# Projections of a transformer layer: the next tile normalised after the second item, attention loads spread over four tiles, router and weight pieces one step later

### Which function is being tuned?

```python
def _layernorm(x, g, b, eps=1e-05):
    mu = x.mean(-1, keepdims=True)
    var = ((x - mu) ** 2).mean(-1, keepdims=True)
    return (x - mu) * jax.lax.rsqrt(var + eps) * g + b

def _block_sparse_self_attn(x, ...):
    q, k, v = jnp.split(x @ qkv_w.T, 3, axis=-1)
    ...
    block_repr = k.reshape(B, nb, BLOCK, D).mean(axis=2)
    r = jax.nn.relu(block_repr @ r_w1.T + r_b1) @ r_w2.T + r_b2
    keep0 = jax.nn.sigmoid(r[0, :, 0]) > 0.5
    ...   # blocks kept, causal mask, softmax(scores) @ v
    return out @ sa_out_w.T + sa_out_b

x = _layernorm(tgt, n1_g, n1_b)
tgt = tgt + _block_sparse_self_attn(x, ...)
x = _layernorm(tgt, n2_g, n2_b)
tgt = tgt + _mha_cross(x, memory, ...)
x = _layernorm(tgt, n3_g, n3_b)
ff = jax.nn.relu(x @ ff_w1.T + ff_b1) @ ff_w2.T + ff_b2
return tgt + ff
```

### What was edited?

It changes the order of work in the projections and leaves the arithmetic as it is. The normalising of the next tile (`settle`) stands after the second item instead of after half of them. The weight pieces are loaded after items 0 and 1 of a tile, and split after half of the items, not at its start. The router's steps come one tile later, its own loads after tile 0, and the small loads behind the second tile of the context. The 14 loads for two turns of the self-attention, issued together after the first item of tile 11, are issued one in three items from there on.

```diff
     def order(self, i, new_pieces, measure, item, settle, turn, router, beside):
         half = len(items) // 2
         router((i, 0))
-        if i < 6:
-            new_pieces([self.AHEAD + 2 * i, self.AHEAD + 2 * i + 1])
         if self.CTX <= i + 1 < self.ALL:
             measure(i + 1)
         for q in range(half):
             item(i, q)
             beside(i, q)
+            if q == 1 and self.CTX <= i + 1 < self.ALL:
+                settle(i + 1)
         router((i, 1))
-        if self.CTX <= i + 1 < self.ALL:
-            settle(i + 1)
+        if i < 6:
+            new_pieces([self.AHEAD + 2 * i, self.AHEAD + 2 * i + 1])
         for q in range(half, len(items)):
...
     # Projections.sync
             load_piece(c)
+        for u in range(KC, self.AHEAD):
+            load_piece(u)
+        load_x(1)
         for dst, src in (... gb, v_bias, *self.smalls):
             sp.dma_start(dst, src).then_inc(self.small_loaded, 16)
-        for u in range(KC, self.AHEAD):
-            load_piece(u)
-        load_x(1)
-        self.router.sync(sp)
         for i in range(self.ALL):
             if i + 2 < self.ALL:
                 load_x(i + 2)
-            if i < 6:
-                load_piece(self.AHEAD + 2 * i)
-                load_piece(self.AHEAD + 2 * i + 1)
             for q in range(len(self.items(i))):
                 store_item(i, q)
+                if q < 2 and i < 6:
+                    load_piece(self.AHEAD + 2 * i + q)
                 beside(i, q)
+            if i == 0:
+                self.router.sync(sp)
...
     # Router: every at == (i, 0) or (i, 1) with i >= 1 becomes i + 1
-        elif at == (1, 0):
+        elif at == (2, 0):
...
     # attention, sync: load takes the parts to load, one DMA each
-        def load(n):
+        def load(n, parts=range(LOADS)):
...
     # first_stages, SyncE
                 def beside(i, q):
                     if (i, q) == (11, 0):
                         sp.wait_ge(p1.emptied, p1.first_item(p1.CTX))
                         p1.stored(sp, 10)
-                        lead("load")
+                    turn, third = divmod((i - 11) * 12 + q, 3)
+                    if 0 <= turn < 14 and third == 0:
+                        lead("load", (turn // 7, [turn % 7]))
                     leading(lead, False)(i, q)
```

More of the change, by code:

```diff
@@ L179, in vector @@
     def vector(self, dve, at):
-        if at == (1, 0):
+        if at == (2, 0):
             dve.wait_ge(self.loaded_x, 16 * HALVES)
@@ L190, in vector @@
             dve.tensor_scalar_add(self.var[:], self.mv[:, :, 1], EPS).then_inc(self.v_step, 1)
-        elif at == (2, 0):
+        elif at == (3, 0):
             dve.wait_ge(self.rstd_ready, 1)
@@ L198, in vector @@
             dve.tensor_copy(self.w2_all[:], self.w2[:, 0:1].to_broadcast([P, P])).then_inc(self.v_step, 1)
-        elif at == (3, 1):
+        elif at == (4, 1):
             dve.wait_ge(self.meaned, 1)
@@ L204, in vector @@
             last.then_inc(self.scaled, 1)
-        elif at == (4, 1):
+        elif at == (5, 1):
             dve.wait_ge(self.keyed, 1)
             dve.tensor_copy(self.key_means[:].rearrange("p c n -> p (c n)"), self.keys_ps).then_inc(self.keys_copied, 1)
-        elif at == (5, 1):
+        elif at == (6, 1):
             dve.wait_ge(self.hid_ready, 1)
@@ L211, in vector @@
                               ALU.max).then_inc(self.relu_done, 1)
-        elif at == (6, 1):
+        elif at == (7, 1):
             dve.wait_ge(self.logits, 1)
@@ L221, in tensor @@
     def tensor(self, pe, at):
-        if at == (3, 0):
+        if at == (4, 0):
             pe.wait_ge(self.consts, 4)
@@ L229, in tensor @@
             last.then_inc(self.meaned, 1)
-        elif at == (4, 0):
+        elif at == (5, 0):
             pe.wait_ge(self.loaded_w, 16 * 2)
@@ L237, in tensor @@
             last.then_inc(self.keyed, 1)
-        elif at == (5, 0):
+        elif at == (6, 0):
             pe.wait_ge(self.keys_copied, 1)
@@ L243, in tensor @@
             last.then_inc(self.hid_ready, 1)
-        elif at == (6, 0):
+        elif at == (7, 0):
             pe.wait_ge(self.v_step, 3)
@@ L1157, in load @@
             heads = "(h r) t -> r h t"
[L1158 to L1164, removed]
+            for part in parts:
+                if part < 6:
+                    src, dst = (q_hi, q_hi, q_lo, k_hi, k_lo, k_hi)[part], (qs if part < 3 else ks)[p]
+                    sp.dma_start(dst[part % 3 * DH:(part % 3 + 1) * DH].bitcast(F32),
+                                 src[n].rearrange(heads, r=DH)).then_inc(loaded[p], 16)
+                else:
+                    sp.dma_start(vs[p][:], v[n].rearrange("k p c -> p k c")).then_inc(loaded[p], 16)
         def rows(n):
@@ L1177, in lead @@
             if what == "load":
-                load(0)
-                load(1)
+                load(*arg)
             elif what == "turn":
@@ L1980, in _ @@
                 lead, main = e.sync(sp)
-                lead("load")
+                lead("load", (0,))
+                lead("load", (1,))
                 lead("turn")
```

### Where does the old version spend its time?

The page is one execution under the profiler, slowest core; times in us unless marked ns, Lnnn a source line. Parts: engine busy times, 40 slices in busy tenths (PEclk is TensorE's granted clock), DMA queues, the critical chain, the costliest instruction groups (busy, mean ns, idle before and its releaser), DMA issues. The chain is left out here.

```text
span 3282.0 us, 39692 instructions
## 1 busy us (share of the span) xinstructions
PE 3014.0 (92%) x15242; PEld 1982.2 (60%) x15242; DVE 1771.1 (54%) x2884; ACT 1226.1 (37%) x2307; POOL 1925.3 (59%) x999
## 2 busy tenths in 40 slices
PE   8998798999999959959999999999968999999999
PEld 6877677544444427744444444444426888888887
DVE  5354455677777727738777777777623222122220
ACT  2222121455555532213666666666642111111111
POOL 3223222588887776633888888888877533333422
PEclk9899999999999979976999999999988999999999
DMA  6454753544555225553242424243023010110100
GB/s 231 148 172 156 196 181 128 111 108 106 120 119 119 59 83 185 199 148 77 67 89 56 100 52 101 55 90 67 11 79 117 26 39 13 39 39 26 39 13 13
DMA packets 199538, 310.17 MB, mean 95 GB/s; under 512 B 15011, under 2 KB 93363, under 8 KB 199347
## 3 DMA queue, kind: packets, MB, share of 16 engines
q1 hardware_dynamic: 199350, 307.64, 34.4%
HBM read 189.04 MB, written 117.44 MB: 93 GB/s over the span
## 5 line engine op out<-in xcount | busy, mean ns | idle before, releaser
L1255 POOL TENSOR_TENSOR e_probs<-e_probs 128x2048 f32<-128x2048 f32 x160 | 731.4, 4579 | 189.7 <-ACT e_probs L1231 184.9
L1231 ACT ACTIVATE e_probs<-e_st 128x512 f32<-128x512 f32 x1024 | 557.4, 598 | 408.5 <-PE e_st L1413 390.6
L1309 DVE TENSOR_REDUCE e_neg_max<-e_nat 128x1 f32<-128x1024 f32 x512 | 602.2, 1218 | 169.8 <-PE e_nat L1396 164.9
L1231 ACT ACTIVATE b_probs<-b_st 128x512 f32<-128x512 f32 (+3 forms) x768 | 340.3, 491 | 280.6 <-PE b_st L1413 271.7
L1306 DVE CUSTOM_DVE_ANT_0 b_nat<-b_nat,mask_qk 128x128 f32<-128x128 f32 (+7 forms) x512 | 374.4, 784 | 82.5 <-PE b_nat L1396 81.3
L1413 PE MATMUL e_st<-e_qs,e_ks 98*128 98x512 f32 x1024 | 395.5, 430 | 10.5 <-DMA e_qs<-e_max_lo 7.2
L1255 POOL TENSOR_TENSOR b_probs<-b_probs 128x1536 f32<-128x1536 f32 (+3 forms) x128 | 374.8, 2928 | 38.5 <-PE b_pv L1425 35.6
L1716 POOL TENSOR_TENSOR m_hid_lo<-m_hid,m_hid_hi 128x512 fp32r<-128x512 f32 x128 | 168.3, 1315 | 390.3 <-DVE m_hid_hi L1753 390.3
L1396 PE MATMUL e_nat<-e_ks,e_qs 96*128 96x512 f32 x1024 | 345.9, 422 | 40.2 <-DMA e_vs<-cv 25.4
L1753 DVE CAST m_hid_hi<-m_hid 128x512 fp32r<-128x512 f32 x128 | 58.8, 459 | 570.0 <-ACT m_hid L1632 570.0
L1413 PEld LDWEIGHTS e_st<-e_qs,e_ks 98*128 98x128 f32 x1024 | 175.8, 189 | 263.7 <-ACT e_probs L1231 195.9
(11 more groups left out here) (180 smaller groups left out, 5197.9 us busy)
## 6 DMA issues: line engine op xcount, KB each, us to landing
b_qs<-sq_hi SPq DMA_DIRECT2D x32, 512.0 KB, 6.9
b_ks<-sk_hi SPq DMA_DIRECT2D x32, 512.0 KB, 14.8
e_qs<-cq_hi SPq DMA_DIRECT2D x32, 512.0 KB, 6.8
e_ks<-ck_hi SPq DMA_DIRECT2D x32, 512.0 KB, 14.6
ck_hi<-p_part_hi SPq DMA_DIRECT2D x32, 256.0 KB, 2.6
ck_lo<-p_part_lo SPq DMA_DIRECT2D x32, 256.0 KB, 2.6
cv<-p_tok_out SPq DMA_DIRECT2D x32, 256.0 KB, 3.0
p_x<-in_x SPq DMA_DIRECT2D x8, 1024.0 KB, 7.5
```

What stands on the lines that cost most here:

```text
L1231: act.activation(probs[:, home(n, k), j, first:TOK], st_ps[:, bank_at("scores", blk), first:TOK], ACT.Exp).then_inc(exped, 1)
L1255: pool.tensor_tensor(into, into, probs[:, home(n, k), :, first:TOK], ALU.add).then_inc(added, 1)
L1309: dve.tensor_reduce(neg_max[:, u:u + 1], found, AX.XY, ALU.max, negate=True).then_inc(maxed, 1)
```

### What were the times without the change?

| | before |
|---|---|
| median of three runs | 3284.16 us (3283.76 to 3287.94) |
| profiled execution, its time | 3283.73 us |
| profiled execution, its span | 3282.0 us |
| TensorE matmul busy | 3014.0 us (92%) |
| VectorE busy | 1771.1 us (54%) |
| ScalarE busy | 1226.1 us (37%) |
| GpSimd busy | 1925.3 us (59%) |
| granted TensorE clock, mean | 0.959 of full speed |

### What was expected?

TensorE was taken to set the time in the projections, so each wait removed shortens the kernel. 31.5 + 13.2 + 12.3 + 5.0 + 3.3 = 65 us, less 5 us, gave 3224 us, range 3209 to 3243.

### Faster or slower?

The kernel now needs 1.5% less time.

| | before | after |
|---|---|---|
| median of four runs each | 3285.09 us | 3233.3 us (3230.82 to 3238.5) |
| ratio | | 0.9846, 95% interval 0.9833 to 0.9858 |
| profiled execution, its time | 3283.73 us | 3233.07 us |
| span | 3282.0 us | 3231.4 us |
| TensorE matmul busy | 3014.0 us | 2997.9 us |

The kernel became 51.8 us faster (46.6 to 54.9 us by the interval); 60 us were forecast. These are TensorE's waits up to 585 us in the changed kernel (line, what ended the wait: total us, times, longest us), and the first scores of the self-attention, `b_nat`, the work that TensorE turns to when the projections run out (the first of the two lines is the kernel before, the second the changed one).

A forecast was written before the change was run, and what follows sets the result against it.

The forecast's parts named there:

- Eight stops before the transposes: Projections: TensorE's eight waits before the next tile's transposes, 31.5 us in sum, all go with VectorE's normalising behind the second item.
- The clock behind these stops: Projections, after each of the eight stops: granted clock of 0.67 costs about 1.65 us more per stop, 13.2 us for eight.
- The stop behind the load burst: Projections: one 12.3 us stop, a store queued behind fourteen attention loads; one load in three items removes it, plus 1.65 us clock.
- The rival of 3292 us: Projections: late pieces and spread loads stop six and four tiles some 7 us each, eating all gained; slower given 0.02.
- The first tile's wait for ScalarE: Nearly all in the first tile: 5.0 us waiting for ScalarE's copies of transposed tiles goes, plus 1.65 us of clock.
- The 5 us taken off for late weight pieces: Tiles 0 to 5 may stop about a microsecond each for later second pieces; spread loads meet four tiles' stores; 5 us off.
- router steps only move by a tile: Projections: the router's steps merely come a tile later; no separate gain or cost was given.

### Why was the prediction right in direction and 8 us high in size?

The main cause of the gain is the earlier normalising. Alone it took the kernel from 3284.26 to 3238.24 us, 46.0 us (41 to 51 by the interval) where the whole change brought 51.8 us. The attention loads spread over four tiles took 14.5 us off by themselves. The third part, the router with its loads, the small loads and the weight pieces one step later, cost 14.9 us by itself. The three add up to 45.6 us, 6 us short of the whole; TensorE's stop of 12.3 us behind the fourteen attention loads, which grows by 5.1 us when only the normalising is earlier, is about that large and may be the reason, but the run of only the first two parts (3222.04 us) spreads too widely to show it.

**Eight stops before the transposes, forecast at 31.5 us of waiting: right.** Before, TensorE waited eight times, 31.5 us in all, for a tile that VectorE began to normalise only then, for 2.85 us each time. The trace calls these waits "issue"; VectorE's timeline gave them their cause, and moving that one call removed all eight.

**The clock behind these stops, forecast at 13.2 us: right in mechanism, and in size as near as single profiles tell.** I took one stretch (a clock of 0.67 over 5 us, 1.65 us lost) times eight. The windows of all eight add up to 10.6 us in the kernel before, as one stop had hardly any loss behind it. Two other kernels kept the eight stops: with only the attention loads spread the windows add up to 15.0 us, and with only the router, the small loads and the weight pieces moved to 12.2 us. With the normalising alone earlier, the stretches stand at 1.00, and the gain of 46.0 us is far more than the waits give: they fell by 27.6 us in all, the eight stops less what another stop grew, and the clock's loss before the scores fell by 12.5 us. Behind the stop of 12.0 us in the changed kernel the granted clock was 0.50 up to 70 us, 0.84 in the next 5 us and 1.00 after that. The Trainium skill, "TensorE: Matmul & The Clock Gate", section "What's actually happening", calls 1.2 GHz the default state from which activity releases the engine to 2.4 GHz, and this trace agrees behind stops. Around the router's steps the clock also fell, with no stop at all, as told below.

**The stop behind the load burst, forecast at 12.3 + 1.65 us: right.** This is the one long wait behind the fourteen attention loads. Spreading them alone measured 14.5 us, against 13.95 us. That it is so near is in part luck: the interval is 9 to 20 us, and the clock behind this stop took 2.8 us and not 1.65. That the spread loads would themselves stop tiles 11 to 14 did not happen: in the changed kernel, with the DMA share at 0.83 from 360 to 405 us, TensorE was busy in 45.00 of 45 us. The rival of 3292 us, in which late pieces stop six tiles and the spread loads four, for 7 us each, lost its second half with that; its first half came as one stop of 12.0 us and two small ones. Its own terms, 70 us of stops against 65 us gained, would have given 3289 us.

**The first tile's wait for ScalarE, forecast to go with 5.0 + 1.65 us: right for the first tile, wrong for the row.** The 4.5 us stop of the first tile went, and with it the 2.8 us of clock behind it. But the sum of TensorE's waits for ScalarE's copies rose from 5.0 to 15.6 us, since the same rearrangement made a larger stop one tile later.

**The 5 us taken off for late weight pieces, "about a microsecond each" in tiles 0 to 5, and "router steps only move by a tile": this step failed.** What was mis-sized is the new wait. I saw that ScalarE would need each piece just before the copies that TensorE waits for, and I priced that by the pieces' place among the items. I did not look at what had been moved ahead of them in SyncE's queue: the router's 3.25 MB, now issued after the first tile. In tile 1 the two pieces landed 8.8 us after their issue (median), ScalarE waited 11.10 us for it, and TensorE stood for 12.0 us and then ran at a clock of 0.50 before it recovered. Two further stops, of 2.3 and 1.3 us in tiles 2 and 3, are the kind that I had forecast; tiles 0, 4 and 5 had none. The three stops add up to 15.6 us, and the clock behind them took 4.2 us more: 19.8 us, where I had taken off 5 us, for these and for the spread loads among the stores, which cost nothing. With only those two pieces issued ahead of the router's loads, and all else as in the change, the kernel took 3219.99 us instead of 3233.3 us. That one order of transfers is worth 13.3 us, more than the whole 9 us between the forecast of 3224 us and the measured time. The router moved by a tile only in TensorE's order; its loads changed their place among the transfers.

**The sum.** 65 - 5 = 60 us were forecast and 51.8 us measured, inside the range of 3209 to 3243 us. Two terms partly hid each other. The new stops cost 14.8 us more than was taken off for them, and the clock around the router's steps was 5.1 us better in the changed kernel's profile (3.4 us lost) than before (8.5 us), which I had not forecast. The rest of the clock's loss that went was 17.6 us (10.6 behind the eight stops, 2.8 behind the load burst's, 4.2 in the first 55 us) against the 16.5 us forecast. With these the profiles' rows give 52 us, as far as the scores began earlier. That the router's clock came out on the good side is luck: in other kernels with the same steps it took up to 10.4 us.

The normalising and the spread loads alone took 3222.04 us, and the whole change with its two pieces put right 3219.99 us. So the third part brings nothing that these runs can tell once its new stop is gone. Whether its other moves help a little is left open.

### What carries over to other kernels?

When a wait is marked "issue", look at what the other engines do in that stretch: the work that ends with the wait may be its cause, and moving that one call alone tests it. It may only need an earlier place in its own engine's order. When a load is moved, read off not only when it is issued but what is now issued before it on the same queue, and which engine's program stands still at its wait: one in-order engine that waits for a piece needed many tiles later can hold up the copy that is needed now. Large loads without haste belong behind the small ones with a date, and a burst of them among stores that hold buffers is better issued one at a time.

### What did the runs show of the hardware that was not expected?

The clock falls around the router's matmuls, which have 2 and 16 columns, although TensorE has no idle time there, and by an amount that differs between profiles. Windows over the two router steps of the kernel before (columns: stretch, us, busy PE, PEld, DVE, ACT, POOL, granted clock, DMA share, GB/s):

```profile
130.00:145.00 15.00, 15.00 (x70) 12.94 (x69) 2.19 (x3) 2.39 (x4) 3.69 (x3) 0.77 0.61 193
95.00:110.00 15.00, 15.00 (x76) 13.82 (x76) 1.16 (x2) 1.24 (x2) 2.51 (x2) 0.66 0.57 175
```

(1 - clock) x time is 8.5 us here. With the steps at the same place it is 5.1 us with the spread loads alone, 8.3 us with the normalising alone, and 10.4 us with both. With the steps one tile later it is 3.4 us in the changed kernel, and 10.2 us each with the third part alone and with the two pieces ahead of the router's loads. The work of these steps is the same in all. So some 7 us of a single profile are open to the granted clock alone, and a forecast for a part of this size should come from several profiles. Each kernel has one profile only, so whether this difference goes with the kernel or with the execution is not shown. One kernel's executions do differ, though: seven of the kernel before, on one chip, reach from 3274.42 us at a mean clock of 0.963 to 3287.19 us at 0.958.

A stop also grew when the tiles before it got faster: with the normalising alone VectorE waited 23.7 us for its store behind the fourteen loads, 19.6 us before, and TensorE 17.4 us instead of 12.3 us.
